# An attention and mixture-of-experts layer: the top-two gate by VectorE's eight-largest instruction, normalisation fused at both ends, and the small tasks dealt anew

## The diff under test

The gate's first steps find the largest and the second largest logit of each token by comparing with a maximum and a table of ranks; they are replaced by the instructions that return a row's eight largest values and their places, one instruction for each of the four groups of 128 tokens. The places are compared with the numbers of the experts, the first chosen expert has weight 1 and the second the exponential of the difference, and the gate has 10 steps in the place of 17. For the first sequence's first normalisation and the last sequence's second one, VectorE adds epsilon itself, and subtraction and scaling are one instruction for each group of 128 tokens, each followed by its own transpose. The products of two expert tasks near the ends (e2a, e2b) are no longer cut into two halves. GpSimd clears both q row buffers after the first 1/sqrt, and does the q split ahead of a mix. Slots of several tasks move by one, the order of "v" and "ctx_t" is exchanged, and fewer tiles and warm-up products run ahead.

```diff
-FIRST_TILES = 28
+FIRST_TILES = 27
 CATCH_UP = 2
-WARM_FIRST, WARM_LAST, WARM_COPY = 40, 6, 2
+WARM_FIRST, WARM_LAST, WARM_COPY = 24, 6, 2
 WARM_LOADS, WARM_MAXIMA, WARM_SLOTS = 30, 2, 5
-GATE_STEPS = 17
+GATE_STEPS = 10
...
-    (11, "v", 1, "A"), (15, "e2a", -2, "D"), (15, "e2b", -2, "A"), (17, "proj", -1, "D"), (21, "xn_t", 2, "A"),
-    (21, "rows2", 0, "A"), (28, "xn2_t", -1, "A"), (28, "q", 2, "A"), (28, "k", 2, "A"), (30, "logits", -1, "D"),
-    (37, "e3a", -2, "D"), (37, "e3b", -2, "A"), (40, "rows3", 0, "A"), (44, "ctx0", 0, "D"), (53, "rows0", 1, "A"),
+    (0, "e1a", -2, "D"), (0, "e1b", -2, "A"), (5, "ctx1", -1, "D"), (6, "rows1", 0, "A"), (11, "v", 1, "A"),
+    (11, "ctx_t", -1, "A"), (15, "e2a", -2, "D"), (15, "e2b", -2, "A"), (17, "proj", -1, "D"), (22, "xn_t", 2, "A"),
+    (22, "rows2", 0, "A"), (28, "xn2_t", -1, "A"), (28, "q", 2, "A"), (28, "k", 2, "A"), (30, "logits", -1, "D"),
+    (37, "e3a", -2, "D"), (37, "e3b", -2, "A"), (41, "rows3", 0, "A"), (44, "ctx0", 0, "D"), (53, "rows0", 1, "A"),
...
-FIRST_HALF = {"e2a": -1, "e2b": 3, "e3a": 13}
+FIRST_HALF = {"e3a": 13}
...
-STATS2_AT, AGGR2_AT, CENTRE2_AT = 18, 19, 20
-GATE_AT, GATE_EXP_AT = 33, 38
-POOL_ORDER = ("split1", "biases", "x_bias", "norm", "mix1", "split2", "norm2", "ksplit", "split3", "mix2", "qsplit",
+STATS2_AT, AGGR2_AT, VAR2_AT, NORM2_AT = 18, 19, 20, 21
+GATE_AT, GATE_EXP_AT = 35, 39
+POOL_ORDER = ("split1", "biases", "x_bias", "norm", "mix1", "split2", "norm2", "ksplit", "split3", "qsplit", "mix2",
...
+            for n in range(NE):
+                pool.memset(numbers[:, n:n + 1], float(n))
+            pool.memset(first_two[:, :, :], 1.0).then_inc(pool_setup, 1)
...
-            pool.memset(q_rows[0][:, :, :].bitcast(F32), 0.0).then_inc(q_cleared, 1)
             pool.wait_ge(pool_setup, POOL_SETUP)
-            pool.wait_ge(ln1, 2)
-            pool.tensor_tensor(var_eps[:, 0:QT], mean_var[:, 0:QT, 1], eps[:, :], ALU.add).then_inc(pool_ln1, 1)
             pool.wait_ge(pool_ln1, 1)
             pool.tensor_tensor(rstd[:, 0:QT], var_eps[:, 0:QT], neg_half[:, :], ALU.pow).then_inc(pool_ln1, 1)
-            pool.memset(q_rows[1][:, :, :].bitcast(F32), 0.0).then_inc(q_cleared, 1)
+            for i in range(2):
+                pool.memset(q_rows[i][:, :, :].bitcast(F32), 0.0).then_inc(q_cleared, 1)
...
-                            pool.wait_ge(ln2, 2 * B)
-                            pool.tensor_tensor(var_eps2[:, :], mean_var2[:, :, 1], eps[:, :], ALU.add)\
-                                .then_inc(ln2_centred, 1)
                             pool.wait_ge(ln2_centred, 3 * B - 2)
                             pool.tensor_tensor(rstd2[:, :], var_eps2[:, :], neg_half[:, :], ALU.pow)\
                                 .then_inc(ln2_centred, 2)
-                            pool.wait_ge(xn2_ready, B)
+
+                            pool.wait_ge(xn2_last, QT)
...
-                        act.activation(g10[:, 1, :, :], g10[:, 0, :, :], ACT.Exp).then_inc(gate_exp, 1)
+                        act.activation(first_two[:, :, 1], apart[:, :], ACT.Exp).then_inc(gate_exp, 1)
...
-                V.tensor_tensor(x_centred[:, :, :], x_all[:, 0:QT, :], per_token(mean_var[:, 0:QT, 0]),
-                                ALU.subtract).then_inc(dve_centred, 1)
-                dve.wait_ge(dve_centred, 1)
+                V.tensor_scalar(var_eps[:, 0:QT], mean_var[:, 0:QT, 1], EPS, None, ALU.add).then_inc(pool_ln1, 1)
                 dve.wait_ge(pool_ln1, 2)
-                V.tensor_tensor(xn[:, :, :], x_centred[:, :, :], per_token(rstd[:, 0:QT]), ALU.mult)\
-                    .then_inc(xn_ready, 1)
+                for t in range(QT):
+                    V.tensor_scalar(xn[:, t, :], x_all[:, t, :], mean_var[:, t, 0:1], rstd[:, t:t + 1],
+                                    ALU.subtract, ALU.mult).then_inc(xn_first, 1)
...
-                    step = V.reduce_max(g4[:, 0, :], logits[:, :, :], AX_X, negate=True)
+                    for t in range(QT):
+                        step = V.max(out=top[:, t, :], in_=logits[:, t, :])
                 else:
                     dve.wait_ge(gate, n + k)
                 if k == 1:
                     wait(dve, gate_exp, b)
-                    step = V.tensor_tensor(g10[:, 0, :, :], logits[:, :, :], wide(g4[:, 0, :]), ALU.add)
+                    step = V.tensor_tensor(apart[:, :], top[:, :, 1], top[:, :, 0], ALU.subtract)
                 elif k == 2:
 
-                    step = V.scalar_tensor_tensor(out=g10[:, 2, :, :], in0=g10[:, 0, :, :], scalar=0.0,
-                                                  in1=order[:, :, :], op0=ALU.is_ge, op1=ALU.mult)
+                    for t in range(QT):
+                        step = V.max_index(out=place[:, t, :], in_max=top[:, t, :], in_values=logits[:, t, :])
                 elif k == 3:
-                    step = V.reduce_max(g4[:, 1, :], g10[:, 2, :, :], AX_X)
+                    step = V.tensor_tensor(chosen[:, :, :, :],
+                                           numbers[:, :].unsqueeze(1).unsqueeze(1).to_broadcast([P, QT, 2, NE]),
+                                           place[:, :, 0:2].unsqueeze(3).to_broadcast([P, QT, 2, NE]), ALU.is_equal)
                 elif k == 4:
-                    step = V.tensor_tensor(g10[:, 3, :, :], g10[:, 2, :, :], wide(g4[:, 1, :]), ALU.is_equal)
+
+                    dve.wait_ge(gate_exp, b + 1)
+                    step = V.tensor_tensor(both[:, :, :, :], chosen[:, :, :, :],
+                                           first_two[:, :, :].unsqueeze(3).to_broadcast([P, QT, 2, NE]), ALU.mult)
                 elif k == 5:
-                    step = V.scalar_tensor_tensor(out=g10[:, 4, :, :], in0=g10[:, 3, :, :], scalar=FAR_BELOW,
-                                                  in1=g10[:, 0, :, :], op0=ALU.mult, op1=ALU.add)
+                    step = V.tensor_tensor(true_w[:, :, :], both[:, :, 0, :], both[:, :, 1, :], ALU.add)
                 elif k == 6:
-                    step = V.reduce_max(g4[:, 2, :], g10[:, 4, :, :], AX_X)
+                    step = V.reduce_sum(g4[:, 0, :], true_w[:, :, :], AX_X)
                 elif k == 7:
-                    step = V.tensor_tensor(g10[:, 5, :, :], g10[:, 4, :, :], wide(g4[:, 2, :]), ALU.subtract)
+
+                    step = V.scalar_tensor_tensor(out=g4[:, 1, :], in0=g4[:, 0, :], scalar=0.0, in1=g4[:, 0, :],
+                                                  op0=ALU.is_le, op1=ALU.add)
                 elif k == 8:
-                    step = V.scalar_tensor_tensor(out=g10[:, 6, :, :], in0=g10[:, 5, :, :], scalar=0.0,
-                                                  in1=order[:, :, :], op0=ALU.is_ge, op1=ALU.mult)
+                    step = V.reciprocal(g4[:, 2, :], g4[:, 1, :])
                 elif k == 9:
...
+                                           g4[:, 2, :].unsqueeze(2).to_broadcast([P, QT, NE]), ALU.mult)
...
-                        if s == CENTRE2_AT and b == B - 1:
+                        if s == VAR2_AT and b == B - 1:
                             dve.wait_ge(ln2, 2 * B)
-                            V.tensor_tensor(x1_centred[:, :, :], x1[:, b % 2, :, :], per_token(mean_var2[:, :, 0]),
-                                            ALU.subtract).then_inc(dve_centred, 1)
-                        if s == CENTRE2_AT + 1 and b == B - 1:
-                            dve.wait_ge(dve_centred, 2)
+                            V.tensor_scalar(var_eps2[:, :], mean_var2[:, :, 1], EPS, None, ALU.add)\
+                                .then_inc(ln2_centred, 1)
+                        if s == NORM2_AT and b == B - 1:
                             dve.wait_ge(ln2_centred, 3 * B)
-                            V.tensor_tensor(xn2[:, :, :], x1_centred[:, :, :], per_token(rstd2[:, :]), ALU.mult)\
-                                .then_inc(xn2_ready, 1)
+                            for t in range(QT):
+                                V.tensor_scalar(xn2[:, t, :], x1[:, b % 2, t, :], mean_var2[:, t, 0:1],
+                                                rstd2[:, t:t + 1], ALU.subtract, ALU.mult).then_inc(xn2_last, 1)
...
-                    pe.wait_ge(xn_ready, b + 1)
+                    wait(pe, xn_ready, b)
                     for t in range(QT):
+                        if b == 0:
+                            pe.wait_ge(xn_first, t + 1)
...
-                    pe.wait_ge(xn2_ready, b + 1)
+                    if b < B - 1:
+                        pe.wait_ge(xn2_ready, b + 1)
                     for t in range(QT):
+                        if b == B - 1:
+                            pe.wait_ge(xn2_last, t + 1)
```

More of the change, by code:

```diff
@@ L34 @@
 V_PITCH = 32 + HD + 1
-FAR_BELOW = -1e38
 BF16_ONES = float(np.array([0x3F803F80], np.uint32).view(np.float32)[0])
@@ L190, in build @@
         zero_rows = sb("zero_rows", [64, S], BF16)
-        order = sb("order", [P, QT, TOPW])
         x_all = sb("x_all", [P, B * QT, P])
@@ L225, in build @@
         logits = sb("logits", [P, QT, TOPW])
```

(23 more changed lines are left out.)

## What the kernel has to compute

```python
# x: (8, 512, 128); 16 heads of 8; 8 true experts and 2 null ones
def attention(x):
    q, k, v = (split_heads(x @ w.T * s + b) for w, s, b in qkv)
    ctx = softmax(q @ k.T / sqrt(8)) @ v
    return merge_heads(ctx) @ w_o.T * s_o + b_o

def experts(x):                                   # x: (tokens, 128)
    probs = softmax(x @ gate_w.T + gate_b)        # (tokens, 10)
    weights, selected = top_k(probs, 2)
    true_w = weights * (selected < 8)
    denom = true_w.sum(-1); denom = where(denom > 0, denom, 1)
    combine_w = scatter(true_w / denom, selected)[:, :8]
    out = x @ expert_w + expert_b                 # (tokens, 8, 128)
    return einsum('te,teh->th', combine_w, out)

x = x + attention(layernorm(x))
x = x + experts(layernorm(x))
```

## Where the time went without the edit

| what | before |
|---|---|
| time, median of three | 483.09 us |
| profiled execution | 481.47 us, span 479.7 us |
| TensorE products, busy | 454.3 us (95%) |
| VectorE, busy | 416.2 us (87%) |
| ScalarE, busy | 338.1 us (70%) |
| GpSimd, busy | 267.7 us (56%) |
| chain that ended last, share of the span | TensorE 50%, VectorE 17% (9% of it row maxima), ScalarE 4% |
| stretch 134 to 186 us: TensorE, VectorE, GpSimd busy | 50.30, 48.24, 33.27 of 52 us |
| stretch 460 to 479.7 us: TensorE, VectorE, GpSimd busy | 13.27, 13.62, 7.52 of 19.7 us |
| the 40 warm-up products before the first transposes | 4.3 us busy |

### Its profile

The page is one execution under the profiler, slowest core; times in us unless marked ns, Lnnn a source line. Parts: engine busy times, 40 slices in busy tenths (PEclk is TensorE's granted clock), DMA queues, the critical chain, the costliest instruction groups (busy, mean ns, idle before and its releaser), DMA issues.

```text
span 479.7 us, 8641 instructions
## 1 busy us (share of the span) xinstructions
PE 454.3 (95%) x2888; PEld 153.4 (32%) x2888; DVE 416.2 (87%) x898; ACT 338.1 (70%) x649; POOL 267.7 (56%) x428
## 2 busy tenths in 40 slices
PE   6999999999999989998999989999999999999985
PEld 5433222432233322432233322432233322332342
DVE  6599899989898999989899898989998999985257
ACT  3127989887788858786787877797687777787411
POOL 7759362364445954666737666559652438053544
PEclk9999999999999999999999999999999999999999
DMA  7402000200021002200021001300022000000001
GB/s 244 136 30 79 30 3 25 95 25 3 18 90 34 4 2 83 79 3 2 25 90 52 3 1 52 101 14 3 23 74 68 1 4 23 3 1 25 0 2 44
DMA packets 19498, 19.13 MB, mean 40 GB/s; under 512 B 3831, under 2 KB 17149, under 8 KB 19454
## 3 DMA queue, kind: packets, MB, share of 16 engines
q1 hardware_dynamic: 18654, 17.93, 11.2%
q10 hardware_dynamic: 800, 0.66, 0.4%
HBM read 2.97 MB, written 2.10 MB: 11 GB/s over the span
## 4 chain that ended last, share of the span: by engine, by line
PE 50%; DVE 17%; ACT 4%; issue 3%; POOL 1%; POOLq 0%; DVEq 0%
PE pv_bank L928 16%; PE a_bank L896 11%; DVE neg_max L699 9%; PE d_bank L1022 6%; PE d_bank L910 4%; ACT probs L638 4%; PE a_bank L1022 3%; PE d_bank L1009 2%; PE a_bank L989 2%; PE d_bank L1018 1%; DVE y_last L758 1%; PE d_bank L948 1%; DVE g L799 1%; PE a_bank L993 1%; PE a_bank L1003 1%
## 5 line engine op out<-in xcount | busy, mean ns | idle before, releaser
L699 DVE TENSOR_REDUCE neg_max<-d_bank 128x1 f32<-128x512 f32 x512 | 323.5, 679 | 30.0 <-PE d_bank L910 28.6
L638 ACT ACTIVATE probs<-a_bank 128x512 f32<-128x512 f32 x512 | 274.0, 597 | 57.7 <-PE a_bank L896 56.5
L910 PE MATMUL d_bank<-k_rows,q_rows 64*128 64x512 bf16 x512 | 162.3, 384 | 5.9 <-DVE neg_max L699 5.1
L896 PE MATMUL a_bank<-q_rows,k_rows 64*128 64x512 bf16 x512 | 157.1, 383 | 5.7 <-ACT probs L638 1.4
L928 PE MATMUL pv_bank<-probs,v_ones 128*32 128x512 f32 x1024 | 137.4, 608 | 0.0
L896 PEld LDWEIGHTS a_bank<-q_rows,k_rows 64*128 64x128 bf16 x512 | 37.1, 94 | 162.8 <-ACT probs L638 113.3
L458 POOL TENSOR_TENSOR max_parts<-neg_max,zeros 128x16 bf16<-128x16 f32 x32 | 7.1, 222 | 90.8 <-DVE neg_max L699 90.8
L494 POOL TENSOR_TENSOR sum<-prod 128x512 f32<-128x512 f32 x29 | 36.8, 1269 | 23.0 <-DVE prod L741 13.1
L910 PEld LDWEIGHTS d_bank<-k_rows,q_rows 64*128 64x128 bf16 x512 | 37.5, 93 | 27.8 <-DVE neg_max L699 25.5
L1022 PE MATMUL d_bank<-w_exp,xn_t 128*128 128x512 f32 x72 | 39.6, 638 | 0.0
L741 DVE TENSOR_TENSOR prod<-d_bank,combine_w 128x512 f32<-128x512 f32 x35 | 24.0, 686 | 16.9 <-PE d_bank L1022 14.5
(11 more groups left out here) (131 smaller groups left out, 501.5 us busy)
## 6 DMA issues: line engine op xcount, KB each, us to landing
q_rows<-qk_parts SPq DMA_DIRECT2D x96, 64.0 KB, 2.1
k_rows<-qk_parts SPq DMA_DIRECT2D x86, 64.0 KB, 2.1
x_all<-x SPq DMA_DIRECT2D x8, 256.0 KB, 5.9
layer_out<-y SPq DMA_DIRECT2D x7, 256.0 KB, 2.0
k_rows<-qk_parts ACTq DMA_DIRECT2D x10, 64.0 KB, 2.3
w_exp<-experts SPq DMA_DIRECT2D x1, 512.0 KB
q_rows<-max_rows SPq DMA_DIRECT2D x32, 16.0 KB
q_rows<-zero_rows SPq DMA_DIRECT2D x6, 64.0 KB
```

Source lines behind the costliest of these rows:

```text
L638: act.activation(probs[:, a % NPROBS, :], tile_of("st", a)[:, :], ACT.Exp).then_inc(a_done, 1)
L699: V.reduce_max(neg_max[:, n % 2, t, c:c + 1], tile_of("s", u)[:, :], AX_X, negate=True)\
L896: T_.matmul(tile_of("st", a)[:, :], k_rows[b % 2][strip, pair, keys], q_rows[b % 2][strip, pair, :], start=True, stop=True).then_inc(a_fil ...
L910: T_.matmul(tile_of("s", u)[:, :], q_rows[b % 2][strip, pair, queries], k_rows[b % 2][strip, pair, :], start=True, stop=True).then_inc(d_f ...
```

## Expected

It took the last sequence's unoverlapped chain to bound the tail and a nearly always busy TensorE the middle. Tail 1.9, head 0.6 and middle 1.5 sum to 4.0 us, leading to 479.1 us, between 476.8 and 481.6 us.

## Timing with the edit

About level: a run takes 0.32% less time than it did.

The changed kernel takes 479.9 us (median of 20 runs, 479.06 to 482.12); the kernel before, also in 20 runs, takes 481.5 us (480.81 to 483.43). The ratio is 0.9968, with a 95% interval of 0.9954 to 0.9982: faster by 1.5 us, and by 0.9 to 2.2 us with the interval. The runs of both kernels fall into two groups some 2 us apart (before 11 runs from 480.81 to 481.56 us and 9 from 482.71 to 483.43 us, after 11 from 479.06 to 480.02 us and 9 from 481.00 to 482.12 us), and the three runs behind the 483.09 us ahead of the prediction are all of the upper group. The profiled execution took 479.79 us, with a span of 478.0 us, where before had 479.7 us.

A forecast was written before the change was run, and what follows sets the result against it.

The forecast's parts named there:

- Start: Head: overlap of the first scaling with the transposes, plus the shorter warm-up, gives 0.6 us.
- the claim that fused steps would overlap the transposes: Head: the first scaling, 0.69 us after a 1.4 us wait, overlaps the transposes; with shorter warm-up 0.6 us gained.
- Middle: Middle sequences: the shorter gate frees some 2 us of VectorE each; 1.5 us in all reaches the time.
- of 16 us of VectorE work I let 1.5 us reach the time: Middle: TensorE is busy 50.30 of 52 us and waits only 4.4 us for maxima, so 1.5 us is gained.
- Uncut expert products and the new places of tasks I count as nothing: Whole kernel: leaving expert products uncut and moving task slots were given no gain.
- Tail: After the last sequence: gate 1.0 us, normalisation addition 0.5 us and overlap 0.4 us give 1.9 us.
- The gate's term: Tail: the gate falls from 3.84 us in 17 steps to 2.8 us in ten, 1.0 us less.
- a guess of 0.5 us each: Tail gate: each of two steps of four instructions on 10 values was put at 0.5 us.
- GpSimd's addition and the handing over: Tail normalisation: GpSimd's 0.72 us addition becomes a VectorE step of about 0.2 us, 0.5 us less.
- The overlap of scaling and transposes: Tail normalisation: 0.70 us scaling and 0.64 us of transposes partly overlap by groups of 128 tokens, 0.4 us less.
- The forecast way to a slower time: Groups of four eat the tail gate's gain and delay maxima; new places add GpSimd waits: 485 us, slower chance 0.06.
- The groups of four: Slower case: 0.3 us an instruction; together in a slot they hold up row maxima a microsecond per sequence.

## Afterwards

### Why the direction was right and the terms were not

The main cause of the outcome: the new gate and the new order of tasks and GpSimd's work win some 4.8 us, nearly all of it in the middle, and the fused first normalisation takes 6.1 us back at the start, because it runs into GpSimd's clears. With gate and order alone on the kernel before it took 476.56 us (ratio 0.9886), with the whole change 479.9 us (0.9968), and with the whole change and the clears held back until the first tile is normalised 474.49 us (0.9829). The prediction was 479.1 us, 4.0 us less than the 483.09 us of its starting runs; the measured 479.9 us is inside its range, but only 1.5 us below the kernel before in 20 runs. That the number came so near is luck: the starting time was 1.6 us too high, the middle won over 4 us more than forecast, the start lost where a gain was forecast, and the tail won half of its term.

- **Start: forecast 0.6 us gained, measured 6.1 us lost.** The step that failed is the claim that fused steps would overlap the transposes. It priced only the fused form and did not ask what GpSimd does in that moment, though the change moved a 1.8 us clear to there in the same lines. One fused instruction took 5.29 us, until 0.08 us after the end of three clears; alone it takes 0.34 us. With the clears held back the four took 1.12 us and the scores began at 18.47 us instead of 24.63 us. With the old form of two inputs, the multiplication took 0.69 us beside the same clears. Four of the six microseconds are the hold itself (the transposed tile was copied at 12.63 us and not 8.52 us); most of the rest is TensorE's, whose four q and k products took 3.75 us after the idle time, 1.96 us before. The trace agrees here with the Trainium skill, "SBUF — State Buffer", section "Who interferes with whom": a VectorE instruction of this kind (tensor_scalar, one tensor read) can take the port pair shared with GpSimd, one of the two then fully blocks, and a two-input one contends only with GpSimd instructions that read. That this instruction used both port pairs is not in a row; that it was blocked is.
- **With the clears held back the start gained nothing either.** The transposes began 1.24 us earlier than before, at 6.64 us, and the scores at 18.47 against 18.50 us. The transposes were slower (1.25 us against 0.60 us), and GpSimd, whose clears now ended later, began its split of q and k at 12.68 us instead of 11.91 us; the scores waited for the transfer behind it. What the fused steps would win if the clears were out of the way altogether, no run shows.
- **Middle: forecast 1.5 us, measured about 5.7 us** (6.88 us in the trace, less 1.2 us of lower clock in the execution before). The step that failed was "of 16 us of VectorE work I let 1.5 us reach the time", argued from TensorE's busy 50.30 of 52 us. The row beside it held most of the answer: 4.4 us of waits for the maxima in five pieces of up to 1.1 us. Four of them were one wait of 1.05 us or so in a sequence, behind a 40-column gate step that took 1.13 us beside a GpSimd instruction that read two tensors. The stretch around it, from slot 35 of a body to slot 2 of the next, fell from 27.3 to 26.0 us in four sequences. That is 1.3 us each, more than the idle time, and it agrees with the waits of TensorE's weight loads for maxima, 3.7 us before and 2.4 us after, which the prediction did not read. VectorE's busy time in the stretch fell by 1.5 us, from 25.97 to 24.43 us, and most of it reached the time.
- **"Uncut expert products and the new places of tasks I count as nothing" failed too.** Of the 27.3 us the gate alone left 26.75 us, the order alone 26.87 us, and both 26.03 us, so the order is worth 0.45 us alone and 0.7 us beside the new gate. With the order alone TensorE's idle waits for maxima were all but gone (0.4 us in all) and yet only 0.45 us were won: the idle time alone does not tell the price. The uncut expert products won some 0.9 us, all in the last body: between its last two copies of value products the four kernels that cut them take 23.3 us, the four that do not 22.4 us, and the difference is three products of 256 columns, 1.2 us busy. This is read from the traces; no run changed it alone.
- **Tail: forecast 1.9 us, measured 0.95 us.** The gate's term was right: from the logits to the weights 3.11 us instead of 4.07 us, with four largest-value instructions in 0.38 us and the four pairs for the places in about 0.65 us, against a guess of 0.5 us each whose sum was right by luck. GpSimd's addition and the handing over gave 0.57 us, as forecast. The overlap of scaling and transposes, forecast 0.4 us, gave 0.04 us: four fused steps take 1.12 us where one whole scaling took 0.69 us. And 0.65 us were given back behind the gate, as the weighed sums now waited 0.50 us for TensorE's expert products, which take as long as before: once the gate is short, the tail is bounded by them. With the new gate but the old normalisation the tail took 26.1 us against 26.45 us before.
- **The forecast way to a slower time did not occur.** The groups of four cost no microsecond of maxima; TensorE's waits for them fell to 1.0 us in all.

### What to carry to other kernels

Before an instruction of VectorE is given another form, look at what GpSimd runs in those microseconds: a fused one-input instruction that is shorter alone can be held for the whole of a row of clears that a two-input one runs beside. In a stretch whose engine is 97% busy, look for its waits that repeat once per sequence before saying how little a relieved neighbour is worth, and count those of its weight loads beside its idle time: here 1.05 us of idle time stood for 1.3 us. In the tail, ask which chain is next longest: here a gate shorter by 0.96 us left only 0.3 us.

### What the runs showed of the hardware

- **Back-to-back clears are one hold.** Three clears that follow each other (3.56 and 1.81 us) held one VectorE instruction for 5.29 us, without letting it in between two of them.
- **TensorE's first products take twice as long until it has worked for a while, and again after an idle time.** In the changed kernel a product of 512 columns took up to 1.19 us at the start, against 0.59 us as the median. With 40 warm-up products (4.30 us) and no idle time behind them, the transposes took 0.27 us each and the four q and k products 1.96 us. With 24 (2.74 us) the transposes took 0.42 to 0.46 us in every run; the products then took 3.75 us behind an idle time of 5.03 or 0.80 us, and 1.96 us behind one of 0.19 us. With 40 and an idle time of 3.80 us they took 3.75 us, and the granted clock reads 0.66 over 8 to 18 us, so part of it ran at 1.2 GHz. In the changed kernel it reads 1.00 although the products took the same 3.75 us, so there the durations tell more than the clock's column. The Trainium skill, "TensorE: Matmul & The Clock Gate", section "What's actually happening", has the two levels of 1.2 and 2.4 GHz, the lower one as the default and after idle time; the doubled durations agree.
- **The clock dips again soon after the first scores, but not in every trace.** Between 24 and 32 us it was 0.63 and 0.52 with the clears held back, and the way from the first scores to the first value copy took 45.77 us against 43.50 us in the changed kernel, where it read 1.00. It is no price of an earlier start alone: the kernel before showed no dip there (43.59 us), but the same start with the new gate alone did (0.67 and 0.50, 45.85 us). So up to 2.3 us of what these traces differ by need not belong to an edit. What decides where the dip falls was not tried.
